# Second cross attention: maxima of the next batch spread over nine key tiles, its rounded operands made earlier

**Profile.** The page is one execution under the profiler, slowest core; times in us unless marked ns, Lnnn a source line. Parts: engine busy times, 40 slices in busy tenths (PEclk is TensorE's granted clock), DMA queues, the critical chain, the costliest instruction groups (busy, mean ns, idle before and its releaser), DMA issues.

```text
span 1125.2 us, 17911 instructions
## 1 busy us (share of the span) xinstructions
PE 951.3 (85%) x5466; PEld 545.4 (48%) x5502; DVE 725.3 (64%) x1115; ACT 566.8 (50%) x1109; POOL 491.2 (44%) x336
## 2 busy tenths in 40 slices
PE   6676676675899799799998698899999999999776
PEld 3332332331444444444444444477677777766344
DVE  3689989969667467467640554476786687673252
ACT  3445444443476466566675567345345434443244
POOL 2596766625433224224100112056777576757001
PEclk9799999996899899899999999689999999999998
DMA  2364534306479448457450300110011000000010
GB/s 63 112 227 165 206 128 146 103 1 122 96 85 151 106 49 146 97 63 136 87 54 1 101 19 15 53 54 27 27 53 50 29 26 26 27 1 0 1 32 27
DMA packets 47941, 81.88 MB, mean 73 GB/s; under 512 B 13553, under 2 KB 27345, under 8 KB 47746
## 3 DMA queue, kind: packets, MB, share of 16 engines
q1 hardware_dynamic: 46722, 75.48, 29.8%
q10 hardware_dynamic: 1152, 5.50, 1.6%
HBM read 68.43 MB, written 10.00 MB: 70 GB/s over the span
## 4 chain that ended last, share of the span: by engine, by line
PE 57%; ACT 7%; DVE 7%; issue 6%; POOL 2%; ACTq 0%; another core or an unknown queue 0%; POOLq 0%; DVEq 0%
PE ps L1402 10%; PE ps L1425 9%; PE ps L741 8%; PE ps L759 7%; PE ps L706 4%; PE ps L1369 4%; DVE arena L926 3%; PE ps L682 2%; PE ps L795 2%; PE ps L1134 2%; PE ps L675 2%; ACT arena L1236 2%; PE ps L1382 1%; POOL arena L1514 1%; PE ps L1443 1%
## 5 line engine op out<-in xcount | busy, mean ns | idle before, releaser
L1514 POOL TENSOR_TENSOR arena<-arena 128x800 f32<-128x800 f32 x96 | 185.0, 1927 | 113.1 <-ACT arena L1486 112.3
L827 ACT ACTIVATE arena<-ps 128x400 f32<-128x400 f32 (+1 forms) x384 | 172.4, 504 | 81.0 <-PE ps L759 78.4
L905 DVE TENSOR_REDUCE arena<-ps 128x1 f32<-128x512 f32 (+3 forms) x273 | 168.0, 653 | 55.5 <-PE ps L706 26.8
L1486 ACT ACTIVATE arena<-arena 128x400 f32<-128x400 f32 x192 | 101.0, 536 | 133.6 <-DVE arena L1544 133.3
L1544 DVE TENSOR_TENSOR arena<-ps,arena 128x400 f32<-128x400 f32 x192 | 106.4, 568 | 88.4 <-PE ps L1425 88.3
L1402 PE MATMUL ps<-arena 128*128 128x400 f32 (+1 forms) x384 | 150.6, 501 | 0.3 <-issue 0.3
L453 POOL TENSOR_TENSOR arena<-arena 128x800 f32<-128x800 f32 x63 | 118.8, 1891 | 50.6 <-DVE arena L552 44.2
L759 PE MATMUL ps<-arena 97*128 97x200 bf16 (+1 forms) x768 | 124.4, 254 | 18.4 <-issue 12.9
L552 DVE TENSOR_TENSOR_SCAN arena<-ps,arena 128x400 f32<-128x400 f32 x128 | 119.6, 977 | 20.5 <-ACT ps L382 10.3
L706 PE MATMUL ps<-arena 128*128 128x512 bf16 (+3 forms) x276 | 107.4, 398 | 16.7 <-DVE arena L926 13.6
L382 ACT ACTIVATE ps<-arena 128x396 f32<-128x396 f32 x128 | 75.2, 594 | 89.9 <-DVE arena L552 84.0
(11 more groups left out here) (206 smaller groups left out, 1405.6 us busy)
## 6 DMA issues: line engine op xcount, KB each, us to landing
arena<-b_rows SPq DMA_DIRECT2D x64, 400.0 KB, 3.5
arena<-k_parts SPq DMA_DIRECT2D x48, 361.0 KB, 13.2
k_parts<-arena SPq DMA_DIRECT2D x8, 1083.0 KB, 5.3
ctxT<-ctx_t SPq DMA_DIRECT2D x10, 722.0 KB, 4.1
arena<-ctx SPq DMA_DIRECT2D x8, 704.0 KB
ctxT<-ctx_t ACTq DMA_DIRECT2D x6, 722.0 KB, 4.8
weights_late<-pack_late SPq DMA_DIRECT2D x1, 1737.5 KB, 8.5
arena<-arena SPq DMA_DIRECT2D x16, 100.0 KB
```

The source lines that it names most:

```text
L827: nc.scalar.activation(PT[kt % 2][0:n, g * HT:(g + 1) * HT], PS[0:n, unit % 3, 0:HT], ACT.Exp).then_inc(exp_done, 1)
L905: nc.vector.tensor_reduce(MX[0:m, t, c:c + 1], PS[0:m, 3 + unit % 2, 0:KC[c][1]], X_AXIS, ALU.max).then_inc(mx_read, 1)
L1514: nc.gpsimd.tensor_tensor(DS[0:n, :], PT5[kt % 2][0:n, :], (ZERO if kt == 0 else DS)[0:n, :], ALU.add).then_inc(ds5, 1)
```

**Old kernel.**

| what | value |
|---|---|
| measured time, median of three | 1132.33 us |
| profiled execution: time, span | 1127.0 us, 1125.2 us |
| TensorE, VectorE, ScalarE, GpSimd busy | 85%, 64%, 50%, 44% |
| value matmuls L1402 | x384, 150.6 us |
| score matmuls L1425 | 3 x 192; 82.2, 66.6 and 66.2 us |
| maxima matmuls L1369 | x168, 78.7 us |
| maxima reductions L1526 | x147, 92.1 us, 650 ns each |
| subtractions L1544 | x192, 106.4 us, 568 ns each |
| starts of score matmuls in a row | 785.44, 785.62, 785.80 us |

**Task.**

```python
q = (x @ Wq).reshape(B, N, HEADS, DIM_HEAD)
k = (context @ Wk).reshape(B, M, HEADS, DIM_HEAD)
v = (context @ Wv).reshape(B, M, HEADS, DIM_HEAD)
sim = jnp.einsum('bihd,bjhd->bhij', q.astype(jnp.float32), k.astype(jnp.float32)) * SCALE
attn = jax.nn.softmax(sim, axis=-1).astype(v.dtype)
out = jnp.einsum('bhij,bjhd->bihd', attn, v).reshape(B, N, INNER)
return out @ Wo + bo
```

**Change tried.** The 21 maxima take turns given by a table: one in tile one (behind the second value matmul), three in each of tiles two to five (behind both score groups and the second value matmul) and two in each of tiles six to nine (behind the score groups). ScalarE rounds the next queries before the first third of the context, both in tile zero, and the other two thirds in tile one. VectorE makes the low part of the queries in tile one, between its two subtractions and the first reduction. The diagonals stay in tile nine. The context's low part on GpSimd is untouched.

```diff
-        MAX5 = (4, 10)
+
+        TURNS5 = {1: (3,), **{kt: (0, 1, 3) for kt in range(2, 6)}, **{kt: (0, 1) for kt in range(6, 10)}}
+        assert sum(map(len, TURNS5.values())) == MAXU5
...
-                def maxima():
+                def maxima(turn):
                     nonlocal nxt
-                    if more and MAX5[0] <= kt and nxt < MAXU5:
+                    if more and turn in TURNS5.get(kt, ()):
                         pe_max5(nxt, 1 - u, following)
                         nxt += 1
...
                         m.then_inc(unit5, 1)
-                        maxima()
+                        maxima(g)
...
                             pv(b, u, kt - 1, g)
-                        maxima()
+                        maxima(2 + g)
...
-                    if more and kt < 3:
-                        act_context5(kt, b + 1, 1 - u)
                     if more and kt == 0:
                         act_queries5(b + 1, 1 - u, 2)
+                        act_context5(0, b + 1, 1 - u)
+                    if more and kt == 1:
+                        act_context5(1, b + 1, 1 - u)
+                        act_context5(2, b + 1, 1 - u)
...
                         subtract(b, u, kt, g)
                         if more:
-                            maxima(following)
+                            maxima(following, g)
+                    if more and kt == min(TURNS5):
+                        dve_queries5(b + 1, 1 - u, 2)
                     for g in range(2):
                         if more:
-                            maxima(following)
-                    if more and kt == MAX5[0] - 2:
-                        dve_queries5(b + 1, 1 - u, 2)
-                    if more and kt == MAX5[1] - 1:
+                            maxima(following, 2 + g)
+                    if more and kt == max(TURNS5):
                         diagonals(b + 1)
```

More of the change, by code:

```diff
@@ L1556, in body, with maxima @@
                 nxt = 0
-                def maxima(b_):
+                def maxima(b_, turn):
                     nonlocal nxt
-                    if more and MAX5[0] <= kt and nxt < MAXU5:
+                    if turn in TURNS5.get(kt, ()):
                         maximum(nxt, b_)
```

**Effect.** New time over old: 1.0181, so slower.

The changed kernel takes 1151.68 us (median, 1150.27 to 1158.74) against 1132.99 us (median of four runs); the ratio of the means is 1.0181, 95% interval 1.0132 to 1.023. The medians lie 18.7 us apart, where 1135 us was forecast. The two profiled executions (1127.0 and 1151.76 us) lie 24.8 us apart, since the one before was faster than each of the four; the table compares these two.

The account below looks back on a forecast made before the run. TensorE was taken to bound the stage. From 1132.3 us, spreading takes off 0.7 and the waits on TensorE's path add 4.1, giving 1135.7; the forecast said 1135 us, range 1130 to 1140, with 0.70 for within 0.5%.

Parts of the forecast that it names:

- the diagonals come some 0.6 us later against tile nine, still ahead of their matmuls: Tile nine: VectorE's diagonals come some 0.6 us later, still ahead of the matmuls using them; no cost in the sum.
- The slower case in the prediction, 1140 us: Late exponentials and later diagonals also delay value and shift matmuls, about 0.5 us more a batch, 1140 us; slower chance 0.20.
- the tile-one stall: End of tile one: the first maximum waits for the low queries, TensorE stands about 0.6 us, seven times, 4 us.
- The late exponentials of tile one: ScalarE's order, queries then contexts, delays tile one's exponentials by 0.3 us, unseen by the value matmuls one tile later.
- VectorE keeps up in the tiles with three maxima: Later tiles: two subtractions and three maxima take VectorE less than the 3.1 us TensorE needs, so VectorE has slack.
- Spreading removes no column, 0.1 us a batch: Spreading maxima over more tiles removes no TensorE column; gain 0.1 us a batch, 0.7 us over seven batches.
- The 23.5 us in which weight loads of maxima waited for VectorE: Maxima tiles before the change: mostly queue waits hidden under fp32 value matmuls; if real standstill, about 1115 us, faster chance 0.10.

**Why the prediction was wrong.**

**What made the change slow.** A batch ends its preparation of the next one in tile nine: VectorE turns the maxima into "diagonals", a product with both inputs in SBUF, while GpSimd adds up the exponentials of the same tile, also with two SBUF inputs. The change puts one of the last maxima behind tile nine's second score group, and the diagonals become ready at the same moment as GpSimd's sum. GpSimd starts first, by 0.01 to 0.03 us (0.10 in the last of these batches), VectorE's operation waits for the end of the sum, and it is recorded at 2.82 instead of 1.09 us (2.74 in the last) in all seven batches with a successor. With one maximum put back from tile nine to tile six the changed kernel took 1135.57 us instead of 1151.68; with only one maximum moved into tile nine the kernel before took 1151.09 us; with GpSimd's sum cut from 800 to 8 columns (most of that tile is left out of the denominators) and VectorE's instructions untouched the changed kernel took 1135.9 us; and with the whole work kept and GpSimd told to wait for the diagonals, 1138.21 us. The runs show that the second operation waits for the end of the first; through which port of the memory it waits, no run tells apart.

The Trainium skill's page "SBUF — State Buffer" (Who interferes with whom) says that a VectorE instruction with two SBUF inputs contends with a GpSimd instruction that reads SBUF, and that issue order decides who blocks. The trace agrees on both: the second to start was the late one each time, 2.82 for 1.09 us on VectorE, and 2.23 for 1.9 us on GpSimd when it came second. The same page of the Trainium skill also says that a VectorE instruction with at most one SBUF input, outside the 2-port modes, does not contend. The trace agrees: subtractions that read PSUM and SBUF keep about 0.56 us beside the same sums (one starts at 793.17, within a sum from 792.43 to 794.34).

**The step that failed: "the diagonals come some 0.6 us later against tile nine, still ahead of their matmuls".** The prediction's sum put this delay at nothing. The 0.6 us was right (0.62: they start 1.29 instead of 0.67 us after the start of tile nine's second subtraction), but their duration of 1.09 us was taken over from a kernel in which GpSimd was idle or came second. It became 2.82 us, and TensorE stood still for 0.57 us a batch ahead of the matmuls that use it. The trace before had the warning: the diagonals, which started at 806.92, ended 0.5 us after GpSimd's sum had begun at 807.53, and the row that holds this sum and the next was 0.4 us longer than twice 1.9. Their lead was 0.61 us, so a delay of 0.62 changed who is first. The delay was compared with the matmuls that use the result, and not with the operation that GpSimd starts at the same time.

**The slower case in the prediction, 1140 us, was too small.** It named late exponentials and late diagonals, but gave them 0.5 us a batch. Measured in batches at full clock: 40.19 - 38.30 = 1.89 us, of which 0.52 is the tile-one stall (38.82 with one maximum put back from tile nine) and 1.37 the collision; the kernel before with the collision alone gives 1.45. TensorE's two recorded waits make up 1.08 of the 1.37: 0.57 ahead of the shift matmuls, and 0.88 instead of 0.37 ahead of the denominators. Seven times 1.89 is 13.2 us. The late exponentials of tile one had no part in it: they start 0.69 us after the start of their subtraction, and 0.61 in the kernel before; 0.3 us of delay had been expected.

**The low clock comes on top.** Between the second batch's queries and the last denominators the granted clock of the changed kernel's trace falls to half in two batches; in the kernel before it doesn't fall there. Windows of the changed kernel (columns: stretch, length, busy time of TensorE, weight loads, VectorE, ScalarE, GpSimd, then the granted clock, DMA share and GB/s):

```profile
900.00:902.00 2.00, 1.28 (x4) 0.37 (x2) 0.00 (x0) 0.00 (x0) 1.92 (x2) 1.00 0.00 0
902.00:904.00 2.00, 1.84 (x3) 0.97 (x4) 0.00 (x0) 0.00 (x0) 0.10 (x1) 0.62 0.00 0
904.00:906.00 2.00, 2.00 (x7) 1.65 (x6) 0.07 (x1) 1.04 (x2) 0.00 (x0) 0.52 0.00 0
906.00:908.00 2.00, 2.00 (x19) 2.00 (x17) 1.96 (x4) 1.63 (x3) 0.07 (x1) 1.00 0.23 63
```

In this batch TensorE had stood 0.57 us ahead of the shift matmuls and 0.88 us ahead of the denominators; then 2.4 GHz became 1.2 for some 3 us, and the batch took 41.89 instead of 40.19 us, the other 41.93. The two dips cost 3.4 us. The second batch's queries, at half clock, took 3.34 instead of 2.03 us, 1.3 more: 13.2 + 3.4 + 1.3 = 17.9, against 17.8 measured from the second batch's queries to the last denominators. The 1.3 us are not the collision's: with both faults away the same queries took 3.4 us. So the runs account for 16.6 of the 18.7 us between the medians, and what the rest is stays open. The kernel before with only the collision had four such dips, and its stretch was 17.7 us longer. Of the kernels whose diagonals were not held up, only the one with GpSimd told to wait had a dip, one, in the batch where TensorE stood 0.70 us ahead of the denominators. That the longer waits bring the dips fits all eight traces, but no run tests it alone; why some batches have one and others with the same waits do not stays open.

**The tile-one stall was right.** The forecast was about 0.6 us in each of seven batches, from the first maximum waiting for the low queries. The trace shows 0.57 in the second batch, and moving that maximum to tile two shortened the batch by 0.54 us (1146.55 us for the kernel). In six of the seven batches the wait is for the low queries; in the first it is for ScalarE's rounded context, 0.5 us. That VectorE keeps up in the tiles with three maxima was right too: it waits there for about 0.34 us a tile. With no maximum in tile one and only one in tile nine the kernel took 1133.71 us.

**"Spreading removes no column, 0.1 us a batch" was right.** Tiles with three maxima repeat every 3.10 us, 0.22 us for each maximum as before. With maxima spread over eight tiles, none in tile one and one in tile nine, a batch is 38.25 us against 38.30: 0.05 us gained, 0.1 forecast. The 23.5 us in which weight loads of maxima waited for VectorE had shrunk to 2.3 in that kernel, so they had been no standstill of TensorE. That they were hidden behind the fp32 value matmuls fits this, and no run shows it by itself.

**What to carry to other kernels.**

When a change shifts an operation of VectorE or GpSimd that reads two operands from SBUF, look at what the other of the two engines starts within the next microsecond, not only at who consumes the result: here whoever was second waited until the other's instruction ended, and 0.6 us decided who that was. Such a wait was recorded as a longer duration and not as idle time, so compare the minimum and the median of one instruction between two traces before reading the waits. If the order matters, put it into the program: one semaphore wait on the engine with slack gave back 13.5 of 18.7 us here, and moving one maximum so that the two no longer met gave back 16.1, all but about what the tile-one stall costs.

**What the runs showed that was not expected.**

The place of one of 21 maxima, a VectorE operation of 0.57 us, moved the kernel by 16 us (1151.68 to 1135.57). The lead that decides is tiny, 0.01 to 0.03 us in six batches and 0.10 in the last, and yet GpSimd had it in all seven batches of each of the three kernels with two maxima in tile nine. It is no play of chance: both operations are released by the same subtraction, one through an exponential of 0.54 us, the other through a maximum of 0.57 and a small reduction of 0.17 us, so each batch repeats the same near tie.

A loss of 1.4 us a batch drew a second one behind it through TensorE's clock: each dip to 1.2 GHz made a batch about 1.7 us longer, and there were two, four and two of them in the profiled executions of the three kernels with the collision.
